# Decoder block: gate projection of the next batch in the second PSUM bank, query and key weights packed on chip, mask in row groups, padded spreading

## The diff under test

Five things. The token transposes (a_xT) and the gate projection (a_ba) write PSUM bank A[1] where they wrote A[0], and so wait for another buffer (the correction u of the batch before, where they waited for its carry block). The weights wq and wk are loaded with one contiguous DMA each, with their padding, into the idle probT, and GpSimd copies them to their dense places in eight instructions. The mask matmul of each score bank contracts over a row group of 32 partitions with a matrix that has a one in the first row, where it contracted over 128 partitions with the identity. The one-hot transpose and the spreading of column weights are padded from 16 to 128 partitions, with two more fills at the start. The order of steps on every engine is another.

```diff
 ORDER = dict(
-    pe="b_v@2 b_x2T@2 a_lb01@1 a_la10@1 b_router@2 b_gu0@2 b_gu1@2 a_la11@1 a_lb10@1 b_gu2@2 a_la20@1 "
-       "a_lb11@1 b_gu3@2 b_dn0@2 a_lb20@1 a_la21@1 b_dn1@2 a_lb21@1 a_vT0@1 a_la30@1 b_k@2 a_la31@1 a_lb30@1 "
-       "a_lb31@1 b_y1T@2 a_pa@1 b_q@2 a_pb@1 c_s a_mt@1 c_pT0 a_vT1@1 a_xT a_sz0@1 c_pT1 a_ba a_qkv0 c_pT2 "
-       "a_o0@1 a_sz1@1 c_pT3 a_qkv1 a_o1@1 c_pv c_R a_z0 a_z1 c_xo a_qkv2 a_qkv3 c_y2T a_dec0 c_h a_ss c_lg "
-       "c_c0 a_st c_c1 c_wT a_kk c_spread a_dec1 c_pj0 b_oT0 b_oT1 c_pj1 b_w0 b_w1 a_la00 b_cT a_qk a_la01 "
-       "a_lb00".split(),
+    pe="a_la11@1 b_gu2@2 b_gu3@2 a_lb11@1 a_la20@1 b_dn0@2 a_lb20@1 a_la21@1 b_dn1@2 a_lb21@1 a_la30@1 a_xT "
+       "b_k@2 a_ba a_la31@1 a_lb30@1 a_lb31@1 b_y1T@2 a_qk@1 a_pa@1 b_q@2 a_pb@1 c_s a_mt@1 a_vT1@1 c_pT0 "
+       "a_sz0@1 a_qkv0 c_pT1 a_o0@1 a_sz1@1 a_qkv1 c_pT2 c_pT3 a_o1@1 c_pv c_R a_z0 a_z1 c_xo a_qkv2 a_qkv3 "
+       "c_y2T a_ss c_h c_c0 c_lg c_c1 a_dec0 a_st c_wT a_kk c_spread a_dec1 c_pj0 b_oT0 c_pj1 b_oT1 b_w0 "
+       "b_w1 a_la00 b_cT a_la01 a_vT0 a_lb00 b_v b_x2T a_lb01 a_la10 b_router b_gu0 b_gu1 a_lb10".split(),
...
-        dense_qk = [(w[:, :, P * o:P * o + P].rearrange("p k (j c d) -> p k j c d", j=4, c=2)[:, i, :, c, :],
-                     w_d.rearrange("p k (a j t) -> p k a j t", a=4, j=4, t=32)[:, i, 2 * o + c, :, 0:HD])
-                    for w, w_d in ((wq, wq_d), (wk, wk_d)) for i in range(KC) for o in range(2) for c in range(2)]
+        raw = probT[:, :, :, :].rearrange("p a b f -> p (a b f)").rearrange("p (w k f) -> p w k f", w=2, k=KC)
+        raw_qk = [(raw[:, i, :, :], w_d) for i, w_d in enumerate((wq_d, wk_d))]
...
             def a_xT(n):
                 pe.wait_ge(*x_norm(n))
                 if not first(n):
-                    pe.wait_ge(*carry_ok(n - 1))
+                    pe.wait_ge(*u_ok(n - 1, 1))
                 for c in range(KC):
-                    last = tr(A[0][:, c * P:(c + 1) * P], xn[:, c * P:(c + 1) * P], ident)
+                    last = tr(A[1][:, c * P:(c + 1) * P], xn[:, c * P:(c + 1) * P], ident)
                 last.then_inc(xnT_ps.sem, 1)
...
-                if g == 1:
-                    pe.wait_ge(*ba_ok(n))
-                elif not first(n):
-                    pe.wait_ge(*(lower_ok(n - 1) if g == 0 else core_ok(n - 1, 4 - g)))
+                pe.wait_ge(*xnT_ok(n))
+                if not first(n):
+                    pe.wait_ge(*(lower_ok(n - 1) if g == 0 else carry_ok(n - 1) if g == 1 else core_ok(n - 1, 4 - g)))
...
             def score_z(n, half):
+                if half == 0 and n < B:
+                    pe.wait_ge(*ba_ok(n + 1))
...
-                    mm(quad(Bk[j]), ident_bf[:, :], fill_bf[:, :].unsqueeze(1).to_broadcast([P, 4, P]), start=True, stop=False)
+                    r = slice(32 * j, 32 * j + 32)
+                    mm(quad(Bk[j]), row0_bf[r, :], fill_bf[r, :].unsqueeze(1).to_broadcast([32, 4, P]), start=True, stop=False)
...
-                tr(Bk[0][0:NCOL, 0:P], onehot[:, :], ident).then_inc(wT_ps.sem, 1)
+                tr(Bk[0][:, 0:P], onehot[:, :], ident).then_inc(wT_ps.sem, 1)
...
+            nc.gpsimd.memset(spread_bf[:, :], 0.0).then_inc(filled.sem, 1)
+            nc.gpsimd.memset(onehot[:, :], 0.0).then_inc(filled.sem, 1)
...
             def before_b():
                 pool.wait_ge(w_b.sem, W_B)
+                for i, w in enumerate((wq, wk)):
+                    for o in range(2):
+                        for c in range(2):
+                            dense = w[:, :, P * o:P * o + P].rearrange("p k (j c d) -> p k j c d", j=4, c=2)[:, :, :, c, :]
+                            padded = raw[:, i, :, P * (2 * o + c):P * (2 * o + c) + P].rearrange("p k (j t) -> p k j t", j=4)[:, :, :, 0:HD]
+                            ts(dense, padded, 1.0, 0.0, ALU.mult, ALU.add).then_inc(packed.sem, 1)
```

More of the change, by code:

```diff
@@ L55 @@
                       ("level1", BLK), ("levels", len(LEVELS) * BLK), ("eye_blocks", BLK),
-                      ("iota", NCOL), ("parity", 2)):
+                      ("iota", NCOL), ("parity", 2), ("row0", 1)):
     CONST[_name] = (_at, _at + _width)
@@ L83, in constants @@
     put("iota", np.tile(np.arange(NCOL)[None, :], (P, 1)))
+    put("row0", (p % 32 == 0) * 1.0)
     put("parity", (p % 32 // HD == np.arange(2)[None, :]) * 1.0)
@@ L111 @@
 ORDER = dict(
-    pe="b_v@2 b_x2T@2 a_lb01@1 a_la10@1 b_router@2 b_gu0@2 b_gu1@2 a_la11@1 a_lb10@1 b_gu2@2 a_la20@1 "
[4 rows of a table removed]
-       "a_lb00".split(),
[L118 to L122, removed]
[3 rows of a table removed]
-       "a_la20 a_lb11 a_score b_act1 b_ys0 a_la21 a_lb20 b_ys1 a_lb21 a_la30 a_la31 b_y1 a_lb30".split(),
-    pool="c_y2b@3 a_rq@1 c_ln2@3 b_xh@2 b_rs@2 b_rd@2 b_rt@2 c_ln3@3 a_xr@1 b_ln0@2 b_y1b@2 a_x a_osc0@1 a_ga "
-       "a_osc1@1 a_g c_ln1 c_rx b_mask c_sig a_sc".split(),
+    pe="a_la11@1 b_gu2@2 b_gu3@2 a_lb11@1 a_la20@1 b_dn0@2 a_lb20@1 a_la21@1 b_dn1@2 a_lb21@1 a_la30@1 a_xT "
[3 rows of a table added]
+       "b_w1 a_la00 b_cT a_la01 a_vT0 a_lb00 b_v b_x2T a_lb01 a_la10 b_router b_gu0 b_gu1 a_lb10".split(),
+    act="b_oT1@2 b_sum@2 b_cT@2 b_x2T@2 b_rl@2 b_sg0@2 a_sum a_mix3@1 b_rt@2 b_sg1@2 a_xT a_ba b_y1T@2 a_zf@1 "
+       "b_q@2 a_zo@1 c_exp0 a_mt@1 c_exp1 a_sz0@1 c_exp2 a_qkv0 a_o0@1 c_exp3 a_sz1@1 c_pT0 c_pT1 a_qkv1 "
+       "a_o1@1 c_R a_ln a_z0 a_mix0 a_mix1 a_z1 a_sq a_qkv2 c_y2T c_h a_qkv3 c_lt a_st a_seg c_c0 c_wT c_c1 "
+       "c_te a_dec0 a_dec1 b_oT0 a_mix2".split(),
+    dve="a_la20@1 a_xn b_ys0@2 a_la21@1 a_lb20@1 b_ys1@2 a_lb21@1 a_la30@1 a_la31@1 b_y1@2 a_lb30@1 a_lb31@1 "
[4 rows of a table added]
+       "a_lb11".split(),
+    pool="b_mask@2 b_rd@2 b_rt@2 a_x b_ln0@2 a_osc0@1 a_ga b_y1b@2 a_osc1@1 c_ln1 c_rx c_y2b a_g c_sig a_sc "
+       "c_ln2 b_rs b_xh a_rq c_ln3 a_xr".split(),
 )
@@ L176, in build @@
         below_bf = sb("below_bf", [P, 4 * P], BF16)
-        spread_bf = sb("spread_bf", [NCOL, 8 * P], BF16)
+        spread_bf = sb("spread_bf", [P, 8 * P], BF16)
         ones = sb("ones", [P, 32])
@@ L234, in build @@
         fill_bf = sb("fill_bf", [P, P], BF16)
+        row0_bf = sb("row0_bf", [P, P], BF16)
         cT = sb("cT", [P, KC, P])
@@ L281, in build @@
         lsm = sb("lsm", [P, 4])
-        onehot = sb("onehot", [P, NCOL])
-        wT = sb("wT", [NCOL, P], BF16)
+        onehot = sb("onehot", [P, P])
+        wT = sb("wT", [P, P], BF16)
         y3p = sb("y3p", [P, D])
@@ L306, in build @@
         w_a, w_b = sig("weights_a"), sig("weights_b")
+        packed = sig("packed", 8)
         wqkvz_in = [sig(f"wqkvz_in{g}") for g in range(6)]
@@ L369, in build @@
         W_A = 16 * (len(loads_a) + len(small_a))
-        W_B = 16 * (len(loads_b) + len(small_b) + len(dense_wo) + len(dense_qk) + len(dense_b))
-        FILLS = 5
-        PREP = 7
+        W_B = 16 * (len(loads_b) + len(small_b) + len(dense_wo) + len(raw_qk) + len(dense_b))
+        FILLS = 7
+        PREP = 8
         def heads(t, half):
@@ L420, in _ @@
                 sp.dma_start(dst[:], src).then_inc(w_b.sem, 16)
-            for dst, src in small_b + dense_wo + dense_qk:
+            for dst, src in small_b + dense_wo + raw_qk:
                 sp.dma_start(dst, src).then_inc(w_b.sem, 16)
@@ L479, in a_ba @@
                 for c in range(KC):
-                    last = mm(A[0][:, D:D + 2 * HV], xnT[:, c, :], wba[:, c, :], start=(c == 0), stop=(c == KC - 1))
+                    last = mm(A[1][:, D:D + 2 * HV], xnT[:, c, :], wba[:, c, :], start=(c == 0), stop=(c == KC - 1))
                 last.then_inc(ba_ps.sem, 1)
@@ L653, in b_k @@
                 pe.wait_ge(*ysum(n, 2))
+                if first(n):
+                    pe.wait_ge(*packed(1))
                 for b in range(2):
@@ L806, in a_xT @@
                 act.wait_ge(*xnT_ps(n))
-                fn(xnT[:, :, :], A[0][:, 0:D], ACT.Copy).then_inc(xnT_ok.sem, 1)
+                fn(xnT[:, :, :], A[1][:, 0:D], ACT.Copy).then_inc(xnT_ok.sem, 1)
             def qkv(n, g):
@@ L825, in a_ba @@
                 act.wait_ge(*ba_ps(n))
-                fn(ba[:, :], A[0][:, D:D + 2 * HV], ACT.Copy).then_inc(ba_ok.sem, 1)
+                fn(ba[:, :], A[1][:, D:D + 2 * HV], ACT.Copy).then_inc(ba_ok.sem, 1)
                 act.wait_ge(*ba_ok(n))
@@ L969, in c_wT @@
                 act.wait_ge(*wT_ps(n))
-                fn(wT[:, :], Bk[0][0:NCOL, 0:P], ACT.Copy).then_inc(wT_ok.sem, 1)
+                fn(wT[:, :], Bk[0][:, 0:P], ACT.Copy).then_inc(wT_ok.sem, 1)
             def before_b():
@@ L1210, in c_route @@
                 dve.wait_ge(*lchain(n, 4))
-                ts(onehot[:, :], con("iota"), lsm[:, 0:1], None, ALU.is_equal).then_inc(lchain.sem, 1)
+                ts(onehot[:, 0:NCOL], con("iota"), lsm[:, 0:1], None, ALU.is_equal).then_inc(lchain.sem, 1)
                 ts(lsm[:, 1:2], lmax[:, 0:1], -0.5, None, ALU.mult).then_inc(lchain.sem, 1)
@@ L1262, in _ @@
             nc.vector.tensor_copy(ident_bf[:, :], ident).then_inc(prep.sem, 1)
```

(3 more changed lines are left out.)

## The computation

```python
def reference(x, ctx, mask, ...):                       # x, ctx: 32 x 128 x 256
    x = layernorm(x + attn(x))      # gated delta rule, 8 value heads of 128; 8 experts, top 2
    x = layernorm(x + xattn(x, ctx, ctx, mask))         # 16 heads of 16
    x = layernorm(x + ffn(x))       # 16 columns of 64 neurons, top 1
    return x

def attn(h):
    x = zrms(h, w_ln1)
    q, k, v, z = split(x @ W_qkvz)                      # 256 x 3072
    b, a = split(x @ W_ba)                              # the gate projection, 256 x 16
    q, k, v = split(silu(causal_dwconv(concat(q, k, v), conv_w)))   # 4 taps
    core = gated_delta_rule(q, k, v, g(a), sigmoid(b)) * silu(z)
    h = h + core @ W_out
    return h + experts(zrms(h, w_ln2))

def xattn(q, k, v, mask):
    scores = einsum('bnlh,bnph->bnlp', heads(q @ Wq.T + bq), heads(k @ Wk.T + bk)) / sqrt(16)
    scores = where(mask, scores, -1e8)
    return softmax(scores) @ heads(v @ Wv.T + bv) @ Wo.T + bo

def ffn(x):
    logits = similarity(x, col_emb) + sigmoid(gelu(x @ gate_w1) @ gate_w2)
    weights = one_hot(top1(logits)) * softmax(logits)
    cols = gelu(einsum('bsd,cdn->bscn', x, W_cols) + b_cols) * weights[..., None]
    return layernorm(cols @ proj_w + proj_b + x)
```

## Baseline

| what | value |
|---|---|
| median of 3 runs | 2304.79 us |
| profiled execution, its own time | 2305.36 us |
| its span in the profile | 2303.6 us |
| TensorE (PE) busy | 2130.6 us, 92% |
| VectorE (DVE) busy | 1657.9 us, 72% |
| ScalarE (ACT) busy | 1374.1 us, 60% |
| GpSimd (POOL) busy | 778.8 us, 34% |
| granted TensorE clock, mean | 0.974 of full |

### Its profile

The page is one execution under the profiler, slowest core; times in us unless marked ns, Lnnn a source line. Parts: engine busy times, 40 slices in busy tenths (PEclk is TensorE's granted clock), DMA queues, the critical chain, the costliest instruction groups (busy, mean ns, idle before and its releaser), DMA issues.

```text
span 2303.6 us, 81126 instructions
## 1 busy us (share of the span) xinstructions
PE 2130.6 (92%) x33068; PEld 1805.7 (78%) x33130; DVE 1657.9 (72%) x5290; ACT 1374.1 (60%) x4262; POOL 778.8 (34%) x1835
## 2 busy tenths in 40 slices
PE   4799999999999999999999999999999999999976
PEld 3687888888878777878888888878878878788864
DVE  3478777777777677777777877767877777777743
ACT  3465556766555765556776555666555666555642
POOL 2233243333233333233343324333324333224321
PEclk8799999999999999999999999999999999999997
DMA  6000000000000000000000000000000000000000
GB/s 208 7 8 10 10 10 7 5 9 10 10 10 7 4 9 10 10 10 7 5 9 9 10 10 7 4 9 10 10 10 7 4 9 9 9 10 7 7 4 5
DMA packets 33954, 30.12 MB, mean 13 GB/s; under 512 B 17680, under 2 KB 31008, under 8 KB 32816
## 3 DMA queue, kind: packets, MB, share of 16 engines
q1 hardware_dynamic: 33584, 24.94, 3.6%
HBM read 20.73 MB, written 4.19 MB: 11 GB/s over the span
## 4 chain that ended last, share of the span: by engine, by line
PE 77%; DVE 14%; ACT 4%; issue 3%; SPq 2%; POOL 1%; DVEq 0%; DMA 0%; POOLq 0%
PE bank_b L641 11%; PE bank_a L463 10%; PE bank_b L738 5%; PE bank_a L473 4%; PE bank_b L761 4%; PE bank_b L649 4%; PE bank_b L602 4%; DVE y1p L1142 3%; PE bank_a L579 3%; PE bank_a L535 3%; PE bank_a L511 3%; PE bank_b L692 3%; ACT prob L926 2%; PE bank_a L586 2%; PE bank_a L545 2%
## 5 line engine op out<-in xcount | busy, mean ns | idle before, releaser
L1013 DVE SCALAR_TENSOR_TENSOR acc<-ypad,convw,acc 128x128 f32<-128x128 f32 x1536 | 429.0, 343 | 112.4 <-ACT acc L815 112.1
L463 PE MATMUL bank_a<-xnT,wqkvz 128*128 128x128 f32 x2048 | 250.6, 279 | 2.0 <-DVE u L1089 2.0
L463 PEld LDWEIGHTS bank_a<-xnT,wqkvz 128*128 128x128 f32 x2048 | 241.4, 194 | 6.2 <-DVE u L1089 4.3
L926 ACT ACTIVATE prob<-bank_b,nmax 128x128 f32<-128x128 f32 x512 | 182.2, 381 | 39.4 <-DVE nmax L1163 38.6
L1378 POOL TENSOR_TENSOR ostat<-ostat 128x4 f32<-128x4 f32 x64 | 20.4, 320 | 504.3 <-ACT gseg L880 502.2
L1424 POOL TENSOR_SCALAR lnv<-mv 128x1 f32<-128x1 f32 x128 | 26.1, 204 | 362.5 <-DVE mv L1103 357.2
L815 ACT ACTIVATE acc<-bank_a,convw 128x128 f32<-128x128 f32 x512 | 148.0, 395 | 0.0
L535 PE MATMUL bank_a<-zblk,kkT 32*32 32x32 f32 x8192 | 119.5, 195 | 22.3 <-DVE zblk L1073 15.6
L906 ACT ACTIVATE prob<-bank_b 128x512 f32<-128x512 f32 x64 | 38.2, 597 | 167.4 <-PE bank_b L641 167.4
L535 PEld LDWEIGHTS bank_a<-zblk,kkT 32*32 32x32 f32 x8192 | 93.7, 107 | 55.8 <-issue 44.5
L545 PE MATMUL bank_a<-ablk,xblk 32*32 32x32 f32 x8192 | 120.0, 195 | 18.6 <-DMA bk<-in_bk_dram 15.1
(11 more groups left out here) (248 smaller groups left out, 5648.2 us busy)
## 6 DMA issues: line engine op xcount, KB each, us to landing
xin<-in_x_dram SPq DMA_DIRECT2D x32, 128.0 KB, 2.0
cin<-in_ctx_dram SPq DMA_DIRECT2D x32, 128.0 KB, 2.1
out_dram<-yout SPq DMA_DIRECT2D x32, 128.0 KB, 1.7
wqkvz<-in_wqkvz_dram SPq DMA_DIRECT2D x6, 512.0 KB, 6.4
wout<-in_wout_dram SPq DMA_DIRECT2D x1, 1024.0 KB, 9.3
wg<-in_wg_dram SPq DMA_DIRECT2D x1, 1024.0 KB, 10.8
wu<-in_wu_dram SPq DMA_DIRECT2D x1, 1024.0 KB, 12.7
wd<-in_wd_dram SPq DMA_DIRECT2D x1, 1024.0 KB, 14.6
```

Of the source, the lines that this page charges most:

```text
L463: last = mm(A[bank][:, b * P:(b + 1) * P], wqkvz[:, c, o:o + P], xnT[:, c, :], start=(c == 0), stop=(c == KC - 1))
L926: last = fn(prob[:, j, b, :], Bk[j][:, b * P:(b + 1) * P], ACT.Exp, scale=HD ** -0.5, bias=nmax[:, 4 * j + b:4 * j + b + 1], accum_out=esu ...
L1013: stt(acc[:, c, :], ypad[:, c, k:k + P], convw[:, c, k:k + 1], acc[:, c, :], ALU.mult, ALU.add).then_inc(conv.sem, 1)
```

## A guess before measuring

The prediction took TensorE, busy 92% of the span, to bound the kernel. Savings of 20 (mask) + 16 (wait for the exponentials) + 5 (start) = 41 us off 2304.8 gave 2264 us; it predicted 2263 us, range 2235 to 2288.

## On the chip

The kernel now needs 1.5% less time.

The kernel after the change took 2270.0 us (median of 4 runs, 2268.3 to 2273.93) against 2305.19 us (4 runs, 2304.69 to 2309.82). The ratio is 0.9847, with a 95% interval of 0.983 to 0.9863: 35 us faster. The forecast was 2263 us, with a range of 2235 to 2288 us.

The account below looks back on a forecast made before the run.

Parts of the forecast that it names:

- the mask matmuls: Ahead of the score matmuls: four row groups take 0.25 to 0.4 us instead of 0.96, saving 20 us in all.
- a transposition put into a wait: Before the first probability transpose: a_vT1 fills the 1.43 us wait, gate projection done earlier; 0.5 us a trip, 16 us.
- the start: TensorE's 15.1 us wait for the last weight DMA: earlier weights and level steps, less some given back, save 5 us.
- The rival that the forecast named: Moved a_xT, a_ba, a_qk and joint packing open VectorE and ScalarE waits over 1.3 us a trip; about 2315 us; slower 0.09.
- fewer small transfers: At the start: fewer small packets and issues bring the last weight DMA earlier by some 3 us.
- level steps of the triangular inverse: At the start: the new lists do two more of them ahead of the last weight wait, saving some 3 us.
- 1 given back: At the start: the two fills and eight packing instructions cost 1 us of the gain.

## Review

### Why the prediction was nearly right, and which steps of it missed

The change made the kernel 35 us faster, 2305.2 to 2270.0 us (ratio 0.9847, 0.983 to 0.9863), and the forecast was 41 us, 2263 us. Its sum had three terms: the mask matmuls, a transposition put into a wait, and the start. The first and the third are there, somewhat larger than forecast. The middle one, 16 us, is not. In its place stand two effects that the forecast did not have: steps that take 13 us more, and 15 us less lost to a low clock of TensorE. That the total came so near is in part luck, since without the gain in clock it would have been some 20 us.

**The main cause: the mask matmuls in row groups.** The four matmuls that start the score banks with the mask went from 0.96 to 0.23 us a trip. The forecast gave them 0.25 to 0.4 us and 20 us in all, with the argument that score matmuls of 32 rows already run side by side. With the mask alone changed, the kernel took 2290.2 us against 2307.2 us, 17 us less; with all of the change but the mask it took 2291.9 us, 22 us more than with it (20 us by the ratios to the kernel before, as the two were timed beside different baselines). The shortest trips differ by 0.82 and 0.79 us. The step was right and a little undersized. VectorE and ScalarE start earlier by what TensorE saves, so the wait behind the scores stayed (1.33 against 1.43 us). The Trainium skill, in "TensorEngine Tiling (Array Packing)", "When to Use Tiling", gives a fourfold row tiling for a contraction of 32; the trace agrees, 0.96 over 0.23 is 4.2.

**The wait for the exponentials: the step that failed.** The forecast took 0.5 us a trip, 16 us in all, from a transposition put into the wait of 1.43 us in which TensorE stands until ScalarE has the exponentials of the attention scores. The wait did fall, to 0.74 us, but it was not the trip's net gain: the third group of the input projection now waits 0.75 us a trip for VectorE to read its PSUM bank (25.0 us over the span, where it was 2.0 us). With everything of the change but the mask, the shortest trip was 68.09 us against 67.67 us before, so order, bank and padding cost 0.42 us a trip where the clock stays up. All waits of TensorE in that trip add up to 2.5 us against 2.6 us, so what left the one wait came back in the other, and the steps themselves take 0.5 us more; which of them, and why, stays open. The rival that the forecast named, moved steps that open new waits, was real, but smaller than the 1.3 us a trip at which it would have eaten the savings.

**What the order brought instead: TensorE's clock.** Ahead of the attention scores lies a stretch in which TensorE has mostly 32x32 blocks and short steps between waits for VectorE. In the kernel before, the granted clock fell to 0.50 there or right behind it in 8 trips, and steps took up to 1.8 times their time (the query projection's eight matmuls 2.08 us instead of 1.16 us). After the change none of the 30 trips between the first mask matmul and that of the 31st batch shows it. The order puts the eight full-size matmuls of a_qk, the products of queries and keys of the gated delta rule (1.0 us), into that stretch, with the token transposes and the gate projection. With a_qk alone put back in its old place the kernel took 2297.8 us instead of 2270.0 us (26 us more by the ratios), the stretches of low clock were 16, and the mean clock 0.965 instead of 0.981, though the shortest trip was 0.15 us shorter. With a_qk alone put into its new place in the kernel before, no such stretch was left around the scores, but TensorE waited 26 us more for VectorE elsewhere and five stretches came there, and the kernel took 2314.9 us against 2307.7 us. Trips longer than the shortest cost 14.6 us less after the change. Most of that is the clock: over these 30 trips the granted clock left out 15.3 us of full-speed time before (an estimate, each 4 us window times what its clock lacks) and nothing after, while the stops of TensorE's issue beyond those of the shortest trip add up to 8.5 us before and 8.7 us after. The forecast read one middle trip at full clock and took it for all, which is why it had no such term. The Trainium skill, in "TensorE: Matmul & The Clock Gate", Part 1, gives this clock a level of 1.2 GHz when the engine is idle and one of 2.4 GHz when it is busy. The trace agrees on the levels, with windows of 1 us at 0.50 and at 1.00, but TensorE was not idle where the clock fell: it was busy 3.25 us of the 4 us ahead of one such fall. What exactly of a_qk keeps the clock up, its full size, its matmuls as against transposes, or its 1.0 us without a wait, was not tried, and why some trips fall and others do not is open. Filling the later wait of 1.43 us with ten transposes left the clock as it was (0.971, 7 low stretches), and the kernel took 2313.1 us against 2307.2 us.

**The start.** TensorE stood 15.1 us for the last weights, and the forecast had 5 us here: 3 from fewer small transfers, a size for which it had no row, 3 from level steps of the triangular inverse done ahead of that wait, and 1 given back. The first mask matmul comes 8.2 us earlier. With only the query and key weights loaded whole and packed on GpSimd it comes 6.3 us earlier, since TensorE goes on at 52.1 us where it was 60.1 us. So the transfers were undersized by half. The level steps brought at most the remaining 2 us, which is less than the 4 us by which the first mask differs among four kernels with the old loads, so their term is not shown. In that run's total the gain did not stand clear of the variation (2304.3 against 2307.2 us, ratio 0.9992, 0.998 to 1.0005).

Put together from the profiles, where the two spans differ by 36 us: mask 24 us (0.79 us in 30 trips), start 8 us, fewer long trips 15 us, last interval 2 us, less 13 us for the longer undisturbed trip (0.42 us in 30 trips). The middle term of the forecast is thus worth 2 us net, the 15 us less the 13 us, where 16 us had been forecast.

### What to carry to other kernels

A matmul that only fills a bank with a mask that is the same for every row does not need all 128 rows of contraction: four of them in four row groups of 32 partitions, each into its own bank, took 0.23 us where they had taken 0.96 us. Read the granted clock in short windows over the whole span before trusting one clean trip: here a stretch of 32x32 blocks and waits cost the steps behind it up to 1.8 times their time, in some trips only, and an independent full-size step of 1.0 us placed there was worth 26 us. A wait that is filled may come back elsewhere: count all waits of a trip, and the lengths of its steps, before booking a gain. And look at the hole that a moved step leaves, which may open a wait of its own.

### What was not expected of the hardware

- A step of 1.0 us moved from one place of the trip to another changed the time by 28 us (26 us by the ratios), with the shortest trip 0.15 us shorter in the slower kernel; its low windows leave out some 39 us of full-speed time, those of the faster kernel none in the same 30 trips.
- The low clock comes in some trips and not in others that have the same instructions and nearly the same waits for other engines: 8 of about 30 before, 11 with only the mask shortened, 16 with a_qk moved back. A stop of TensorE's issue ahead of it is neither needed (11 of the 16 have none) nor enough (a trip with one of 0.95 us kept its clock).
- Spreading with 128 rows of contraction instead of 16 had nearly the same mean duration for one matmul (219 and 215 ns), and copying a quarter of wq or wk on GpSimd took 0.30 us (four in 1.10 us).
